# Issuing the 128 loads of feed-forward weight chunks from GpSimd's queue in place of SP's queue

### Which function is being tuned?

```python
# x: (4, 8192, 1024) float32
def attn(x):                       # SHIFTS = -32,-16,-4,-1,1,4,16,32
    v = einsum('bld,ed->ble', x, value_W)
    stacked = stack([v] + [roll(v, -s, axis=1) for s in SHIFTS], axis=2)
    gates = sigmoid(einsum('bld,ed->ble', x, gate_W)).reshape(B, L, 9, D)
    return layernorm(sum(stacked * gates, axis=2)) * gamma + beta

def weight_quant(w):               # ternary weights
    scale = 1.0 / clip(mean(abs(w)), 1e-05)
    return clip(round(w * scale), -1, 1) / scale

def ffn(x):                        # 1024 -> 4096 -> 1024
    h = einsum('bsd,hd->bsh', act_quant(x), weight_quant(w1))
    h = silu(depthwise_conv1d(h, conv_w, conv_b))      # 3 taps along the tokens
    return einsum('bsd,hd->bsh', act_quant(h), weight_quant(w2))

x = x + layernorm(attn(layernorm(x)))
x = x + layernorm(ffn(layernorm(x)))
```

### What was edited?

The two loads of a chunk, one for each pass, go from SP's program to GpSimd's, with the same waits, at the same ticks. In GpSimd's program they stand behind the tick's column of the value tiles' layer norm (`deviation`) and ahead of the tick's columns of the layer norm chain.

```diff
@@ the loop over ticks of block.sync
-                c = ABS_AT.get(tick + 5)
-                if c is not None:
-                    if c >= NWF:
-                        E.wait_ge(s_wab, c - NWF + 1)
-                    E.dma_start(out=wf[:, c % NWF, :], in_=w_chunk(c)).then_inc(s_wld[c % NWF], 16)
-                c = QUANT_AT.get(tick + 4)
-                if c is not None:
-                    if c >= NWF:
-                        E.wait_ge(s_wq8, c - NWF + 1)
-                    else:
-                        E.wait_ge(s_wab, NW - NWF + c + 1)
-                    E.dma_start(out=wf[:, c % NWF, :], in_=w_chunk(c)).then_inc(s_wld[c % NWF], 16)
@@ the loop over ticks of block.gpsimd
                 k = LN_AT.get(tick - 1)
                 if k is not None:
                     deviation(k)
+
+                c = ABS_AT.get(tick + 5)
+                if c is not None:
+                    if c >= NWF:
+                        E.wait_ge(s_wab, c - NWF + 1)
+                    E.dma_start(out=wf[:, c % NWF, :], in_=w_chunk(c)).then_inc(s_wld[c % NWF], 16)
+                c = QUANT_AT.get(tick + 4)
+                if c is not None:
+                    if c >= NWF:
+                        E.wait_ge(s_wq8, c - NWF + 1)
+                    else:
+                        E.wait_ge(s_wab, NW - NWF + c + 1)
+                    E.dma_start(out=wf[:, c % NWF, :], in_=w_chunk(c)).then_inc(s_wld[c % NWF], 16)
```

### Where does the old version spend its time?

One profiled execution on the slowest core, in us unless ns is written; L12 is line 12 of the kernel. 1 busy time (PEld: TensorE's weight loads), 2 busy tenths in 40 slices (PEclk: granted clock), 3 DMA queues, 4 the chain that ended last, 5 costly groups with the idle time before them and its releaser, 6 DMA issues.

```text
span 2157.8 us, 34855 instructions; the slowest of 8 cores (2120.0 to 2157.8 us)
## 1 busy us (share of the span) xinstructions
PE 2047.9 (95%) x10466; PEld 996.9 (46%) x10466; DVE 1511.8 (70%) x2199; ACT 1153.7 (53%) x1599; POOL 514.1 (24%) x856
## 2 busy tenths in 40 slices
PE   5998998999998999999999979999999999999998
PEld 2443443444443444444444545454454544555553
DVE  3245653487753777637765897988979889788784
ACT  2222223676754688778983754555455554444430
POOL 2000000366512554015530001222212222001111
PEclk9999999999999999999999999999999999999999
DMA  9799999999999799999987221212242231211112
GB/s 210 194 234 214 249 244 191 342 322 327 315 263 288 252 313 310 308 329 299 313 302 211 75 103 45 65 49 89 69 79 65 62 88 50 60 50 40 40 46 82
DMA packets 170546, 387.78 MB, mean 180 GB/s; under 512 B 71702, under 2 KB 80230, under 8 KB 163704
## 3 DMA queue, kind: packets, MB, share of 16 engines
q1 hardware_dynamic: 135896, 278.55, 43.9%
q10 hardware_dynamic: 32592, 86.03, 10.9%
q0 software_dynamic: 1872, 20.97, 6.3%
HBM read 303.05 MB, written 88.64 MB: 182 GB/s over the span
## 4 chain that ended last, share of the span: by engine, by line
PE 75%; DVE 8%; DMA 7%; issue 5%; SPq 4%; ACT 1%; POOL 0%; DVEq 0%; ACTq 0%; POOLq 0%
PE ps L1146 39%; PE ps L1163 16%; PE ps L1201 15%; PE ps L1132 3%; SPq L446 3%; DMA vr<-v_dram 2%; DVE cv L757 2%; DMA gate_t<-gate_prep 1%; DMA x1T<-x_dram 1%; DVE cv L736 1%; DMA v_dram<-gr 1%; DVE hsb L885 1%; DMA gate_t<-gw_dram 1%; DVE hsa L885 1%; DMA gate_t<-value_prep 1%
## 5 line engine op out<-in xcount | busy, mean ns | idle before, releaser
L1146 PE MATMUL ps<-gate_t,x1T 128*128 128x512 bf16 x4608 | 1001.4, 380 | 16.6 <-DMA gate_t<-gate_prep 9.2
L1146 PEld LDWEIGHTS ps<-gate_t,x1T 128*128 128x128 bf16 x4608 | 451.2, 98 | 564.1 <-issue 25.8
L1163 PE MATMUL ps<-k3w,m_t 128*128 128x386 bf16 (+1 forms) x2816 | 499.1, 323 | 28.7 <-DVE cv L757 27.6
L953 ACT ACTIVATE gr<-ps 128x1024 bf16<-128x1024 f32 x288 | 291.3, 1017 | 342.2 <-PE ps L1146 292.5
L981 ACT ACTIVATE cv<-ps,cw_s 128x384 f32<-128x384 f32 (+1 forms) x352 | 200.8, 570 | 379.2 <-PE ps L1163 379.2
L1163 PEld LDWEIGHTS ps<-k3w,m_t 128*128 128x128 fp8e4 x2816 | 272.0, 98 | 249.0 <-issue 58.2
L731 DVE TENSOR_TENSOR pr<-gr,vr 128x1024 bf16<-128x1024 bf16 x256 | 176.5, 689 | 282.7 <-ACT gr L953 235.9
L736 DVE SCALAR_TENSOR_TENSOR cv<-ps,cw_s,cv 128x384 f32<-128x384 f32 (+1 forms) x352 | 210.8, 599 | 117.7 <-ACT cv L981 116.9
L751 DVE TENSOR_TENSOR acc<-acc,pr 128x1024 f32<-128x1024 f32 x224 | 272.7, 1218 | 0.0
L1201 PE MATMUL ps<-m_t,hsa 128*128 128x512 fp8e4 x896 | 216.3, 380 | 0.0
L757 DVE SCALAR_TENSOR_TENSOR cv<-ps,cw_s,cv 128x384 f32<-128x384 f32 (+1 forms) x352 | 209.8, 596 | 0.0
(11 more groups left out here) (121 smaller groups left out, 1841.7 us busy)
## 6 DMA issues: line engine op xcount, KB each, us to landing
vr<-v_dram SPq DMA_DIRECT2D x259, 256.0 KB, 9.1
wf<-w_prep SPq DMA_DIRECT2D x128, 512.0 KB, 10.8
gate_t<-gw_dram SPq DMA_DIRECT2D x27, 2048.0 KB, 12.0
gate_t<-gate_prep POOLq DMA_DIRECT2D x9, 2048.0 KB, 19.0
gw_dram<-gate_t ACTq DMA_DIRECT2D x9, 2048.0 KB, 15.8
xt<-x_tm SPq DMA_DIRECT2D x32, 512.0 KB, 9.8
x_dram<-acc ACTq DMA_DIRECT2D x32, 512.0 KB, 7.8
xt<-x_dram SPq DMA_DIRECT2D x32, 512.0 KB, 4.1
```

Of the source, the lines that this page charges most:

```text
L953: E.activation(gr[:, GR_NUM[s] % 3, :], ps[:, u:u + 2, :], AF.Sigmoid).then_inc(s_ev, 1)
L1146: mm = E.matmul(ps[:, u + h, :], x1T[:, t % 9, kc, :], gate_t[:, unit % 2, kc, 512 * h:512 * h + 512], start=(kc == 0), stop=(kc == DC - 1))
L1163: mm = E.matmul(ps[:, W1_BANK[f], 0:w], m1_t[:, hc, 128 * kc:128 * kc + 128], k3w[p % 2][:, kc, 0:w], start=(kc == 0), stop=(kc == DC - 1))
```

### How long did it take before?

| | before |
|---|---|
| time, median of 3 runs | 2265.85 us (2150.91 to 2321.8) |
| time of the profiled execution | 2159.32 us |
| its span, slowest core | 2157.8 us |
| PE busy | 2047.9 us (95%) |
| DVE busy | 1511.8 us (70%) |
| ACT busy | 1153.7 us (53%) |
| POOL busy | 514.1 us (24%) |
| DMA queue q1 (hardware) | 278.55 MB, 43.9% of 16 engines |
| DMA queue q0 (software) | 20.97 MB, 6.3% of 16 engines |

### Did it help?

Slower: a run takes 3.1% more time than it did.

The change made the kernel slower: the ratio to the time before is 1.0309, with a 95% interval of 1.0276 to 1.0342, 66 us on 2150.

The account below looks back on a forecast made before the run. It took TensorE to bound the gating stage and summed the terms to -5 us of 2157.8. It predicted 2260 us, range 2140 to 2310, mostly from the spread of times before (2150.91 to 2321.8 us).

Parts of the forecast that it names:

- the slack of the first pass: First pass over the chunks: TensorE busy 338.52 of 360 us, so at most 21.5 us, 1.0% of the span, could be won.
- The first term of its sum: First pass: transposed tiles no longer lie behind 512 KB chunks on SP's queue, winning 5 to 8 of 18.2 us.
- The second step that failed: GpSimd, both passes: 128 issues of about 0.62 us, 79 us in all, delay only columns of a chain TensorE doesn't await.
- strongest way to the other side: Loads behind GpSimd's waits for VectorE delay ScalarE's evictions: ten 6 us stalls add 60 us, about 2325 us; slower: 0.14.

### Why was the prediction wrong?

**The main cause.** The loads of weight chunks (512 KB each) became late, and with them ScalarE, which works on the chunks in two passes (absolute sums, then rounding) and also evicts TensorE's results from PSUM: while the chunks passed, TensorE stood 16.4 to 29.6 us by core for evictions (median 24.0), and before not at all. GpSimd works through its program in order, and a load whose slot in the ring of four had long been free stood behind columns of the layer norm chain, small operations on 128 numbers: in a turn shown by the trace the slot was free at 1011.1 us, GpSimd worked on other columns and then, from 1019.9 to 1028.2, on six columns just ahead of the load, and only at 1028.13 was the load issued. ScalarE stood 5.7 us for it. With only the second pass's loads on GpSimd the kernel took 1.0152 times the time before; with the same loads two ticks (steps of 3.45 us) earlier in GpSimd's program, ahead of those columns, 1.0030. ScalarE's wait for chunks in that pass fell from 58.6 to 2.9 us, and TensorE's for evictions, 11.7 to 18.0 us by core, to 0.5 at most. This makes up the second pass's part of the loss, about 27 of the 48 us by which the gating stage became longer, and some of the first pass's.

**The second cause, in the first pass above all.** There the bytes of chunks also hold up the loads that bring TensorE its transposed tiles. On SP's queue the chunk loads stood in one line with the transposing loads where one group of token tiles follows another; GpSimd issues them while SP issues the transposing loads. TensorE's waits for transposed tiles rose from a median of 3.1 us to 17.0. With the first pass's loads alone on GpSimd, six ticks ahead, the kernel took 1.0123 times the time before; with the 15 chunk loads around the transposing loads cut to an eighth of their bytes, 0.9990, and the waits fell from a median of 23.7 us to 4.2. In the change itself TensorE stood about as long in the first pass for evictions (median 10.5 us) as for transposed tiles (10.2, against 1.5 before). Going from five ticks to six took nearly all the waits for evictions away, but the first pass's median fell only from 352.2 to 346.2 us, while the waits for tiles became longer. The Trainium skill, "DMA: Bandwidth & Descriptors", section "SWDGE vs HWDGE vs iDMA", says that the software and the hardware queues feed different internal queues of each DMA engine, which serves them in turn. The trace fits this without proving it: a core's slowest transposing load landed later (24.4 against 18.6 us on the median of the cores) and the chunk loads from GpSimd sooner than from SP (8.3 against 10.8 us), but SP's value loads landed sooner as well (7.1 against 9.1 us).

On the medians of the cores, 24 us more for evictions and 14 more for tiles, less 3 that it no longer stood for gate weights, are 35 of the 48 us. Some 10 more lie in the matmuls themselves: on the slowest core the same 10466 took 2057.6 us in place of 2047.9, at a mean granted clock of 0.985 in place of 0.988. Why was not tried.

**Step by step.** The prediction began right: TensorE bounds the stage, and the slack of the first pass, 21.5 us, was the most that could be won. It read the second pass's 460 of 460 us only as nothing to win; it also meant no slack to take up a late load.

The first term of its sum had the wrong sign. It counted 5 to 8 us of the 18.2 us of waits for transposed tiles as won, since those loads would no longer lie behind 512 KB chunks. Here the second queue did not take the bytes out of the way but let them run at the same time, on DMA engines that were at 0.99, and the waits rose by 14 us on the median. Besides, the 18.2 us came from the worst of eight cores; the median core stood 3.1 us, so there was little to win.

The second step that failed: that GpSimd's columns feed a chain that TensorE doesn't wait for, so that 79 us of issues on an engine with time to spare cost nothing. ScalarE and VectorE work on this chain in the same program order as on the evictions, so a column or a chunk that is late stops the evictions, and TensorE stood 24.0 us on the median for these. The prediction looked at the length of an issue (0.62 us, right: 0.6 measured) and not at what stands ahead of it in the new queue. Its strongest way to the other side came close: a load behind a wait, ScalarE standing, evictions held up. It priced this at 60 us, the loss was 66, and it gave slower by over 2% a chance of 0.14. But it took GpSimd's waits for VectorE (23.6 us) as the danger. What held the load in the turn shown was GpSimd's own work, with six columns of 8.3 us just ahead of the load, once in every seven ticks; and the transposed tiles, more than a third of TensorE's added waits, were not in it. So the closeness of the 60 us is in part luck. The range of 2140 to 2310 us tells nothing either way: it was the spread of the times before, and the medians of both kernels lie in it.

### What carries over to other kernels?

When a load moves to another queue, write down what stands ahead of it in that engine's order, how long that takes, and how much lead is left: here 8.3 us of columns and 9 us until the chunk was there, against four ticks of 3.45 us (the second pass before: 379.9 us for 110 ticks). An engine with a small busy share can still be a bad issuer if its work lies in bursts on which the consumers of the load also wait; two ticks more of lead gave nearly all of the second pass's loss back. And taking loads out of a queue also takes away the order that kept them from running beside a transfer that matters more: here, on DMA engines 0.99 busy, TensorE's waits for that transfer rose by 14 us.

### What did the runs show of the hardware?

Columns of 128 numbers were unexpectedly slow on GpSimd: the multiply by `rc` and clamp (L617) took 0.30 us at its fastest, 0.76 at the median and 1.63 on the mean of the gating stage, before the change as after it; the longest single one took 9.6 us before and 6.7 after. The view of groups of the kernel after, gating stage, GpSimd:

```profile
L617 POOL TENSOR_SCALAR c_t<-c_t,c_rc 128x1 f32<-128x1 f32 (+1 forms) x25 | 40.7, 1627 | 4.4 <-POOL c_t L616 4.4
L570 POOL DMA_DIRECT2D wf<-w_prep x64 | 38.9, 609 | 34.7 <-ACT wq L1017 22.7 <-POOL c_rc L610 7.5 <-issue 4.4
```

The issue of a load of 512 KB costs GpSimd 0.6 us, and one such column 1.6 us on the mean. Why the columns are slow was not tried.
